# Linear attention plus a routed MLP on one core: attention with 32-column stationary operands in column groups, and routing one period later

**Trace summary.** One profiled execution on the slowest core, in us unless ns is written; L12 is line 12 of the kernel. 1 busy time (PEld: TensorE's weight loads), 2 busy tenths in 40 slices (PEclk: granted clock), 3 DMA queues, 4 the chain that ended last, 5 costly groups with the idle time before them and its releaser, 6 DMA issues.

```text
span 342.8 us, 8623 instructions
## 1 busy us (share of the span) xinstructions
PE 309.4 (90%) x2444; PEld 292.8 (85%) x2444; DVE 218.2 (64%) x820; ACT 188.8 (55%) x495; POOL 186.1 (54%) x210
## 2 busy tenths in 40 slices
PE   6999999999999999999898959999999999999900
PEld 3799999888898889989787949999999999999800
DVE  2545766577678777757467583455445788888561
ACT  4656556455564555645633624655656567777632
POOL 2600225645666456663536677777555565766631
PEclk9999999999999999999969987999999999999955
DMA  5980102001111131000000123344216433542330
GB/s 153 346 226 0 33 1 57 25 26 55 33 54 32 49 90 55 26 33 26 24 27 25 41 79 96 95 111 111 65 45 196 143 114 116 163 158 74 108 123 31
DMA packets 23693, 27.96 MB, mean 82 GB/s; under 512 B 4263, under 2 KB 16722, under 8 KB 23648
## 3 DMA queue, kind: packets, MB, share of 16 engines
q1 hardware_dynamic: 19328, 18.88, 19.0%
q0 software_dynamic: 4320, 8.53, 7.3%
HBM read 16.24 MB, written 11.62 MB: 81 GB/s over the span
## 4 chain that ended last, share of the span: by engine, by line
PE 47%; issue 19%; POOL 17%; DVE 9%; DMA 3%; ACT 1%; DVEq 1%; POOLq 0%; SPq 0%; ACTq 0%
PE pair L705 18%; POOL routed_rows L383 9%; PE pair L722 9%; PE bank L722 9%; POOL rs L364 4%; PE pair L697 2%; POOL inv_norm L368 2%; POOL xb L359 2%; PE bank L558 1%; PE bank L545 1%; PE bank L632 1%; DMA x_tok<-in_L_attn_x_dram 1%; DVE best_i L975 1%; DVE w_t L1167 1%; DVE best L970 1%
## 5 line engine op out<-in xcount | busy, mean ns | idle before, releaser
L842 ACT ACTIVATE h<-pair,w_t 128x128 f32<-128x128 f32 x284 | 81.2, 369 | 60.9 <-PE pair L705 59.4
L406 POOL DMA_INDIRECT expert_rows<-y_sb,xt x71 | 72.5, 1021 | 41.0 <-DVE y_sb L1176 29.5
L383 POOL DMA_INDIRECT routed_rows<-x,slot_of x64 | 65.2, 1019 | 52.9 <-issue 46.5
L705 PE MATMUL pair<-xtT,w_t 128*128 128x128 f32 x568 | 79.3, 285 | 1.5 <-DVE w_t L1167 1.3
L705 PEld LDWEIGHTS pair<-xtT,w_t 128*128 128x128 f32 x568 | 72.3, 200 | 2.6 <-DVE w_t L1167 2.3
L772 ACT ACTIVATE expo<-pair 128x1024 f32<-128x1024 f32 x32 | 32.8, 1025 | 29.8 <-PE pair L506 29.8
L1167 DVE COPY w_t<-w_sb 128x516 f32 x71 | 31.9, 449 | 25.8 <-issue 25.3
L722 PE MATMUL pair<-w_sb,h 128*128 x288 | 38.8, 278 | 0.4 <-ACT h L842 0.4
L722 PE MATMUL bank<-w_sb,h 128*128 x280 | 37.8, 279 | 0.0
L722 PEld LDWEIGHTS pair<-w_sb,h 128*128 128x128 f32 x288 | 35.8, 196 | 0.6 <-issue 0.6
L558 PEld LDWEIGHTS bank<-kv_bd,q_feat 128*128 128x128 f32 x256 | 33.0, 191 | 2.4
(11 more groups left out here) (182 smaller groups left out, 485.3 us busy)
## 6 DMA issues: line engine op xcount, KB each, us to landing
xt<-routed_rows SPq DMA_DIRECT2D x71, 66.0 KB, 1.9
yb<-expert_rows SPq DMA_DIRECT2D x7, 512.0 KB
x_tok<-in_L_attn_x_dram SPq DMA_DIRECT2D x8, 256.0 KB, 2.8
w_sb<-in_L_ffn_W_dram SPq DMA_DIRECT2D x1, 2048.0 KB, 9.4
out_dram<-z SPq DMA_DIRECT2D x7, 256.0 KB, 2.1
expert_rows<-y_sb,xt POOLq DMA_INDIRECT x71, 2.5
routed_rows<-x,slot_of POOLq DMA_INDIRECT x64, 2.4
routed_rows<-pad_rows SPq DMA_DIRECT2D x8, 66.0 KB, 1.7
```

Source lines behind the costliest of these rows:

```text
L383: pool.indirect_dma_start(out=xs_dram, out_offset=bass.IndirectOffsetOnAxis(ap=slot_of[:, s, t, k:k + 1], axis=0), in_=x2[:, s * T + t, :] ...
L406: pool.indirect_dma_start(out=y_dram, out_offset=bass.IndirectOffsetOnAxis(ap=xt_u[:, i % XR, D:D + 1], axis=0), in_=y_sb[:, i % YR, :], i ...
L705: mm = nc.tensor.matmul(B[i % 2][:, cols(c)], w1_t[:, i % WR, cols(c)], xtT[:, i % 2, :], start=True, stop=True)
L842: ins = nc.scalar.activation(h[:, i % 2, cols(c)], B[i % 2][:, cols(c)], ACT.Gelu, bias=w1_t[:, i % WR, F + c:F + c + 1])
```

**Old kernel.**

| | before |
|---|---|
| runs, us | 345.47, 348.31, 350.6 (median 348.31) |
| profiled execution: its own time, its span | 344.63 us, 342.8 us |
| granted TensorE clock, mean | 0.957 |
| PE (TensorE matmul) busy | 309.4 us, 90% of the span |
| PEld (weight load) busy | 292.8 us, 85% |
| DVE (VectorE) busy | 218.2 us, 64% |
| ACT (ScalarE) busy | 188.8 us, 55% |
| POOL (GpSimd) busy | 186.1 us, 54% |
| chain that ended last | PE 47%, issue 19%, POOL 17%, DVE 9% |

**Computes.**

```python
q, k, v = heads(x @ w_qkv)                              # 16 heads of 8
q_proj, k_proj = elu1(q @ proj[h]), elu1(k @ proj[h])   # 32 features a head; elu1 = x+1 or exp(x)
kv   = einsum('bhnf,bhnd->bhfd', k_proj, v)
attn = einsum('bhnf,bhfd->bhnd', q_proj, kv)
attn = attn / (einsum('bhnf,bhf->bhn', q_proj, k_proj.sum(2)) + 1e-8)
x = layernorm(x + attn @ w_out + b_out)

proj = x @ Wp.T
scores = l2norm(proj) @ l2norm(sim_matrix).T / temperature
top_v, top_i = top_k(scores, 2); gate = softmax(top_v)
out = sum over the 2 chosen e of gate[e] * (gelu(x @ W1[e] + b1[e]) @ W2[e] + b2[e])
x = layernorm(x + out)
```

**Patch.** The sums over keys are computed with 32 columns of the values (or of ones) stationary and 128 columns of key features moving, in four column groups of the array, for values and for the key sum apart; they are masked once, transposed, and used as 32-column stationary operands for the numerators (512 moving) and for a compact table of denominators (128 x 128). The reciprocal is spread over the heads by a matmul, and one multiplication gives the transposed attention, so the transposes of the attention are gone. The bias, `x` and the removal of the row mean are accumulated into the bank of the output projection (`bo3`, `center`, `wo_c`), which replaces the addition on GpSimd, that on VectorE, and the subtraction of the mean. All filler matmuls are gone. Copies of values and sums move to ScalarE; gate, top two, ranks and scatters of a sequence are placed anew, the scatters one period later.

```diff
-    PE_TAIL = {0: "gate6_num", 1: "num", 2: "attnT", 3: "rank6_mix", 6: "x2T", 7: "gate7", 10: "rank7"}
-    ACT_TAIL = {1: "squares6", 2: "attnT", 4: "tanh6", 6: "x2T", 7: "squares7", 10: "tanh7"}
-    DVE_TAIL = {1: "guard6_heads", 2: "heads_top6", 3: "route6_stats", 5: "rows", 8: "guard7", 9: "top7", 10: "route7"}
+    PE_TAIL = {0: "num7_x2T6", 1: "expand7", 2: "gate6_mix7", 5: "rank6", 6: "x2T7", 7: "gate7", 10: "rank7"}
+    ACT_TAIL = {0: "num7_x2T6", 2: "squares6", 5: "tanh6", 6: "x2T7", 7: "squares7", 10: "tanh7"}
+    DVE_TAIL = {0: "invert7", 1: "attn7", 3: "guard6_stats7", 4: "top6", 5: "rows7", 6: "route6", 8: "guard7", 9: "top7",
+                11: "route7"}
...
-            def bias_x(s):
-                pool.wait_ge(s_x_in[s % 2], 16 * (s // 2) + 16)
-                wait_if(pool, s_ln1, 4 * (s - XB) + 1)
-                nc.gpsimd.tensor_tensor(xb[:, s % XB, :, :], x_tok[:, s % 2, :, :],
-                                        bo[:, :].unsqueeze(1).broadcast_to([P, T, D]), ALU.add).then_inc(s_xb, 1)
-
             def root_ln1(s):
...
-                r, q = s - 1, s - 2
-                if q >= 1:
-                    second_choice(q - 1, (0, 1))
+                r, q, o = s - 1, s - 2, s - 3
+                if o >= 0:
+                    first_choice(o, range(T))
                 if q >= 0:
                     root_norm(q)
-                if q >= 1:
-                    second_choice(q - 1, (2, 3))
-                if s + 1 < SEQS:
-                    bias_x(s + 1)
-                if q >= 0:
-                    first_choice(q, (0, 1, 2))
                 if r >= 0:
                     root_ln1(r)
-                if q >= 0:
-                    first_choice(q, (3,))
+                if o >= 0:
+                    second_choice(o, range(T))
+            first_choice(SEQS - 3, range(T))
+            root_norm(SEQS - 2)
+            root_ln1(SEQS - 1)
             second_choice(SEQS - 3, range(T))
-
-            root_norm(SEQS - 2)
-            first_choice(SEQS - 2, (0, 1))
-            root_ln1(SEQS - 1)
-            first_choice(SEQS - 2, (2, 3))
             scatter_y(0)
             scatter_y(1)
-            second_choice(SEQS - 2, (0,))
+            first_choice(SEQS - 2, range(T))
             root_norm(SEQS - 1)
-            second_choice(SEQS - 2, (1, 2, 3))
             scatter_y(2)
+            second_choice(SEQS - 2, range(T))
             first_choice(SEQS - 1, range(T))
...
+            def sums(s):
+                pe.wait_ge(s_feat, 4 * s + 2)
+                pe.wait_ge(s_v_tok, s + 1)
+                wait_if(pe, s_scores, s - 1)
+                if s == 0:
+                    pe.wait_ge(s_ones, 4)
+                for w in range(2):
+                    for t in range(T):
+                        for c in range(FC):
+                            at = t * D + c * G
+                            rows = v_tok[:, at:at + G] if w == 0 else ones_g[:, :]
+                            mm = nc.tensor.matmul(B[5][c * G:(c + 1) * G, w * P:(w + 1) * P], rows, k_feat[:, t, cols(c)],
+                                                  start=(t == 0), stop=(t == T - 1))
+                mm.then_inc(s_kv, 1)
+
+            def transpose_sums(s):
+                pe.wait_ge(s_kv_m, s + 1)
+                for w in range(2):
+                    mm = nc.tensor.transpose(B[5][:, cols(w)], kv_m[:, w, :], ident[:, :])
+                mm.then_inc(s_kv_T, 1)
+
+            def numerators(s):
+                pe.wait_ge(s_feat, 4 * s + 4)
+                pe.wait_ge(s_kv_w, s + 1)
+                wait_if(pe, s_x2, s)
+                if s == 0:
+                    pe.wait_ge(s_gw, 2)
+                for c in range(FC):
+                    mm = nc.tensor.matmul(B[6][c * G:(c + 1) * G, :], kv_w[:, c * G:(c + 1) * G], q_feat[:, c, :],
+                                          start=True, stop=True)
+                mm.then_inc(s_num, 1)
+
+            def denominators(s):
+                if s >= 2:
+                    pe.wait_ge(s_pos, 4 * (s - 2) + 2)
+                for c in range(FC):
+                    for t in range(T):
+                        mm = nc.tensor.matmul(B[7][t * G:(t + 1) * G, 0:P], ks_w[:, c * G:(c + 1) * G], q_feat[:, c, cols(t)],
+                                              start=(c == 0), stop=(c == FC - 1))
+                mm.then_inc(s_den, 1)
+
+            def expand(s):
+                pe.wait_ge(s_inv, s + 1)
+                if s == 0:
+                    pe.wait_ge(s_ones, 5)
                 for t in range(T):
-                    mm = nc.tensor.matmul(B[5][:, c * KC:(c + 1) * KC], k_feat[:, t, cols(c)],
-                                          v_ext[:, t, c * HC:(c + 1) * HC, :], start=(t == 0), stop=(t == T - 1))
-                if c == FC - 1:
-                    mm.then_inc(s_kv, 1)
-
-            def numerators(s, t):
-                if t == 0:
-                    pe.wait_ge(s_feat, 4 * s + 4)
-                    pe.wait_ge(s_kv_bd, s + 1)
-                if t == 2 and s + 1 < SEQS:
-                    pe.wait_ge(s_v_ext, s + 2)
-                for c in range(FC):
-                    at = (t % 2 * FC + c) * KC
-                    mm = nc.tensor.matmul(B[6 if t < 2 else 4][:, at:at + KC], q_feat[:, c, cols(t)],
-                                          kv_bd[:, c, :, :], start=True, stop=True)
-                if t % 2 == 1:
-                    mm.then_inc(s_num, 1)
-
-            def transpose_attn(s):
-                pe.wait_ge(s_attn, 2 * s + 2)
+                    mm = nc.tensor.matmul(B[7][:, cols(t)], spread[:, t, :], inv_den[:, :], start=True, stop=True)
+                mm.then_inc(s_spread, 1)
+
+            def mix_x(s):
+                pe.wait_ge(s_num_sb, s + 1)
+                if s == 0:
+                    pe.wait_ge(s_bo3, 1)
+                    pe.wait_ge(s_ones, 6)
+                nc.tensor.matmul(B[6], ones_b[0:3, :], bo3[:, :, :].rearrange("k t d -> k (t d)"), start=True, stop=False)
                 for t in range(T):
-                    mm = nc.tensor.transpose(B[6][:, cols(t)], attn[:, t, :, :].rearrange("p h i -> p (h i)"),
-                                             ident[:, :])
-                mm.then_inc(s_aT, 1)
+                    nc.tensor.matmul(B[6][:, cols(t)], xT[:, s % 2, cols(t)], center[:, :], start=False, stop=False)
 
             def mix_heads(s):
                 pe.wait_ge(s_attnT, s + 1)
-                if s < SEQS - 1:
-                    wait_if(pe, s_pos, 4 * (s - 1) + 2)
-                else:
-                    pe.wait_ge(s_scores, s)
+                if s == 0:
+                    pe.wait_ge(s_wo_c, 3)
                 for t in range(T):
-                    mm = nc.tensor.matmul(B[7][:, cols(t)], attnT[:, cols(t)], wo[:, :], start=True, stop=True)
+                    mm = nc.tensor.matmul(B[6][:, cols(t)], attnT[:, cols(t)], wo_c[:, :], start=False, stop=(t == T - 1))
                 mm.then_inc(s_mix, 1)
 
             def transpose_x2(s):
...
             for s in range(1, SEQS):
                 r, q = s - 1, s - 2
-                values(s)
-                if s == 1:
-                    pe.wait_ge(s_gw, 2)
+                numerators(r)
+                denominators(r)
                 if q >= 0:
-                    gate(q, 0)
-                    gate(q, 1)
+                    transpose_x2(q)
                 keys(s, 0, 0)
-                numerators(r, 0)
                 keys(s, 0, 1)
-                numerators(r, 1)
+                if q >= 0:
+                    gate(q)
+                expand(r)
+                mix_x(r)
                 keys(s, 1, 0)
-                numerators(r, 2)
                 keys(s, 1, 1)
-                numerators(r, 3)
-                if q >= 0:
-                    rank(q)
+                mix_heads(r)
                 queries(s, 0, 0)
                 queries(s, 0, 1)
-                fill(5, B[5])
-                transpose_attn(r)
-                fill(5, B[5])
-                sum_keys_values(s, 0)
-                mix_heads(r)
                 if s + 1 < SEQS:
                     transpose_x(s + 1)
                 queries(s, 1, 0)
-                sum_keys_values(s, 1)
                 queries(s, 1, 1)
-                sum_keys_values(s, 2)
-                sum_keys_values(s, 3)
-                fill(3, B[6])
-                transpose_x2(r)
+                sums(s)
+                if s + 1 < SEQS:
+                    values(s + 1)
+                transpose_sums(s)
+                if q >= 0:
+                    rank(q)
...
+            def take_values(s):
+                act.wait_ge(s_v, s + 1)
+                nc.scalar.activation(v_tok[:, :], B[4], ACT.Copy).then_inc(s_v_tok, 1)
+
+            def take_sums(s):
+                act.wait_ge(s_kv_T, s + 1)
+                if s == 0:
+                    act.wait_ge(s_ones, 4)
+                nc.scalar.activation(kv_w[:, :], B[5][:, 0:P], ACT.Copy)
```

(224 more changed lines are left out.)

139 lines of the change are left out of this document (74 added, 65 removed).

**Effect.** Slower: a run takes 0.91% more time than it did.

The changed kernel takes 351.14 us (median of 15 runs, 345.82 to 353.22) against 347.88 us before (15 runs, 344.41 to 355.4). The ratio is 1.0091, with a 95% interval of 1.0047 to 1.0136: 2 to 5 us slower, where 14 us faster was forecast. The profiled execution took 345.82 us, its span is 344.1 us, its mean granted clock 0.947. It is the fastest of the fifteen, so the profiles of before and after lie only 1.3 us apart where the medians lie 3.3 us apart; the other executions of the changed kernel have mean clocks of 0.924 to 0.953.

What follows compares the result with a forecast made beforehand. TensorE was taken to bound the attention stage; 7.7 us added against 9.8 removed a period, period about 19 us, so 348 - 16 over seven periods + 2 for GpSimd's tail = 334 us, range 314 to 353.

Steps and rivals of the forecast that it cites:

- TensorE bounds the kernel: Attention stage: TensorE taken as the bound, busy 19.2 of 20 us at clock 1.00, against VectorE 15.8 and ScalarE 10.1.
- the fillers' 2.9 us: TensorE, each attention period: 26 filler passes removed, counted as 2.9 of the 9.8 us taken out.
- The price of the 32-column passes: New attention passes on TensorE: 128 units at a guessed 0.04 to 0.045 us, about 5.5 us a period.
- the rival in which the groups don't overlap: Column groups on TensorE: each unit costs 0.111 us, period grows 6.6 us, about 394 us; no separate chance given.
- The period falls to about 19 us: Attention period: from 21.3 to about 19 us, 2.3 less, some 16 us over seven periods.
- a chain of waits: ScalarE, attention period: numerators, keys, four exps, sums and next numerators estimated at some 17 us, waits included.
- The loss in the tail: GpSimd, between last period and second tile list: four more scatters where TensorE already idles, 2 us given back.
- The clock: TensorE without fillers idles at period end, clock falls to its lower level, most gain goes; no separate chance given.

**Why the prediction was wrong.**

The prediction said 334 us, from 2.3 us less in each of seven attention periods, and 2 us given back in the tail. The kernel took 351.14 us against 347.88 before.

**The main cause.** TensorE's work shrank by more than forecast (the new passes took 3.76 us a period, not 5.5), and the time did not, because TensorE's work did not set the period, before or after. After the change two waits of TensorE, 3.03 and 1.61 us of a period of 20.78 us, take up what was saved; both end with VectorE, whose program has the masking of the sums, which waits for TensorE, ahead of a feature block whose input is ready. Moving two feature blocks ahead, with no work removed, brought the changed kernel from 351.14 to 330.72 us and the period from 20.8 to 18.4 us; with the multiplication that makes the gate's scores moved ahead too it took 323.34 us.

**"TensorE bounds the kernel": it was busy 19.2 of 20 us.** This is the step that failed. The busy share held 2.9 us a period of filler matmuls, which wait for nothing. With these alone taken out of the kernel before, the period at full clock was 21.31 us against 21.28, and TensorE's waits for VectorE grew from 0.8 to 3.7 us in it. What loop of engines held the old period stays open. Taking the fillers' 2.9 us off the period as if they were useful work was the same error in the sum.

**The price of the 32-column passes** (stationary operands of 32 columns, in four column groups) was a guess of 0.04 to 0.045 us per 128 moving columns, 5.5 us a period, and the forecast was said to hang on it. They took 3.76 us, 0.029 us a unit (128 units), so the guess was too high, in the favourable direction, and the rival in which the groups don't overlap (394 us) did not occur. A full-width pass takes 0.111 us, 3.8 times as long. The Trainium skill, TensorEngine Tiling (Array Packing), section Theoretical Speedup, gives up to 4 times for a small dimension of 32 or less; the trace agrees, with 3.8 times.

**"The period falls to about 19 us."** The prediction saw that a chain of waits could hold the period, but put it on ScalarE, whose chain it estimated at 17 us. ScalarE is not what ended TensorE's waits: with both moves in VectorE's program the periods were 17.1 to 17.9 us. The forecast missed that the new VectorE order puts a wait on TensorE's sums ahead of work that was ready. The period at full clock fell by 0.5 us, to 20.8. Measured by the roots (GpSimd's power -1/2 of the layer norm's variance, once a sequence), the seven periods took 147.2 us before and 145.0 after, a gain of 2.2 us, not 16. A further 5.2 us came ahead of the first root, which the forecast left out: the first output projection, and with it the root, now comes 7.1 us after the first numerators instead of 10.5.

**The loss in the tail was put at 2 us, for four more scatters on GpSimd.** The mechanism was right and the size was not. Six more scatters of 1.28 us stand behind the last root, 7.7 us, and the part from that root to the end took 166.8 us instead of 158.0. With GpSimd's new order alone in the old kernel that part took 165.1 us, so some 7.0 of the 8.7 us are its doing. The forecast counted only the four scatters that moved behind the last period; two more stood ahead of the last root before and now stand behind it. It also counted on idle time of TensorE in which they would cost little. The longest idle time there before (3.25 us) came from VectorE, which was building the list of tiles, and the last routed scatter was already close to mattering: tile 18, the first that needs it, began without a wait, 5.8 us after it. In the changed kernel that scatter started at the same time (213.2 us, 213.3 before), so of the 5.1 us that TensorE was ahead at tile 17 only 0.85 were left at tile 18.

**The clock** was named as a milder risk. With 19 filler matmuls a period put back into the two waits the kernel took 344.3 us, about 1.4% less; the clock is a part of the loss, and without it there would still be no gain that is clear of the noise (ratio to the kernel before 0.9953, 0.9903 to 1.0003). The Trainium skill, TensorE: Matmul & The Clock Gate, section HAM oscillation — how this bites in real kernels, warns of kernels that alternate between matmuls and stalls; here the granted clock fell to its lower level (1.2 GHz of 2.4) behind some of the 3.03 us waits and not behind others. The eight passes of the numerators show 1.94 us behind the wait that ended at 144.70 us and 1.06 us behind the one that ended at 101.55; from 60 to 120 us the windows show 1.00 with the same waits, from 120 to 180 us 0.91.

Together, in the profiled executions: 5.2 us gained ahead of the first root, 2.2 in the seven periods (slowed ones among them), 8.7 lost behind the last root, 1.3 us more in all.

**What to carry to other kernels.**

An engine that is busy 96% of a stage need not bound it if part of its work is filler. The fillers must be taken out of the busy time first, and then the question is which wait would appear in their place; the two short waits for VectorE in each old period (0.8 us) were the sign. Before counting a saving on one engine, walk the other engines' programs in order through one period, and look for an instruction whose input comes late standing ahead of one whose input is ready. And at the seam of two stages, count what the slowest queue still has to do behind the last event of the first stage.

**What the runs showed of the hardware.**

Matmuls with 32 stationary columns and 128 moving ones in four column groups follow each other at 0.90/32 = 0.028 us a pass (the sums over the values in the changed kernel, 95.15 to 96.05), and a switch from these to full-width matmuls adds at most about 0.1 us: the second block of sums, the last before full-width matmuls, takes 0.99 us where the first takes 0.90. Other seams show as much: eight full-width passes of the spreading take 0.98 us up to the bias matmul (106.24 to 107.22), and the eight of the output projection 0.80 (109.94 to 110.74). The Trainium skill, TensorEngine Tiling (Array Packing), section Key Properties, says that a change of tiling mode drains TensorE; no run here separates such a drain from the other seams, and if there is one, it costs no more than 0.09 us here.

An indirect scatter of 128 routed rows from GpSimd takes 1.28 us from start to start when several stand in a row. From the start of the last one to the first matmul of the tile that waits for it are 5.1 us: 5.06 to 5.15 us in the six kernels of this case in which tile 18 waited for that scatter.

The price of leaving fillers out is not one number. Taking 13 a period out of the old kernel lost 3.0%, with a mean clock of 0.894 to 0.916; leaving them out of the new one lost some 1.4%, with 0.947 in the profiled execution. Why the two differ no run shows.
